# Zero rows written from an on-chip tile, probabilities scaled inside their splits, another order of expert loads and routing

### What is the reference?

```python
x = x + quantised_matmul(layernorm(x), ctx)
x = x + quantised_ffn(layernorm(x))            # w_gate, w_up, w_down: 1376 wide, 4 bit blocks
x = x + cross_attention(layernorm(x), ctx)     # 32 heads, 8 key heads, 128 each
x = x + moe(layernorm(x))

# attention, for each head
scores = einsum(q, k) * scale + attention_mask
attn = softmax(scores)
out = einsum(attn, v) @ o_proj_w.T

# mixture of experts
scores = softmax(xt @ router_w + router_b) + router_bias
# the best 2 of the 4 groups of experts are kept, and of those the best 2 experts
h = silu(xt @ w1 + b1) * (xt @ w2 + b2)        # each expert: 512 -> 128
y += gate[e] * (h @ w3 + b3)
z = silu(xt @ sw1 + sb1) * (xt @ sw2 + sb2) @ sw3 + sb3     # shared, 256 wide
```

### What was edited?

The table of sorted rows is cleared by writes from a zeroed tile in SBUF, issued by SyncE among the first loads, where it was cleared by copies of the weights' zero rows, one beside each of the first 23 weight blocks. GpSimd scales the reciprocal of the softmax sum (128x1) in place of the 128x512 probabilities; ScalarE and VectorE apply that scale while they make the high and low part. The ring of raw expert weights has five buffers for four, all experts but the two shared ones are split by VectorE, and five loads (6 to 10) are issued between the last attention step and the reads of the sorted rows, with none right behind the first four reads. The normalised tokens of the last part have their own buffer; VectorE makes the low parts of their rows; the scaling of biases and router weights is spread over earlier attention steps; the low parts of experts 2 and 3 are made after the shared experts' gates; and the shared experts' products for the last 128 tokens stand behind those for the others.

```diff
 KB = 4
 KW = 4
 WS = FT
-ER = 4
+ER = 5
 SC = 8
-POOL_LOW = (0, 1, 4, 7, 13, 15, 17)
+POOL_LOW = (0, 1)
 
 
 class Chain:
...
                     sp.wait_ge(w_deq, n - RAW + 1)
                 sp.dma_start(raws[n % RAW], ffn_w[:, n]).then_inc(in_raw[n % 2], 16)
 
-
-            blank = ffn_w[F % P:, FT - 1].unsqueeze(0).broadcast_to([P // F_PAD, F_PAD, D])
-            blocks = [xs_d[i * P:(i + 1) * P].bitcast(F32).rearrange("(a b) d -> a b d", b=F_PAD) for i in range(TILES)]
-
             def kw_load(c):
                 if c >= 1:
                     sp.wait_ge(kw_lo, KD * c)
...
                                        wt[:, n % DQ]).then_inc(w_tr[n % DQ], 16)
 
             kw_load(0)
+            def clear(lo, hi):
+                for n in range(lo, hi):
+                    sp.dma_start(xs_d[n * P:(n + 1) * P], blank).then_inc(filled, 16)
+
             for n in range(RAW):
                 ring(n)
+            sp.wait_ge(const_g, 4)
+            clear(0, 8)
             kw_load(1)
+            clear(8, 19)
             ring(RAW)
             kw_load(2)
+            clear(19, TILES)
 
             def turn_k(u):
                 c, m = u // MT, u % MT
...
                 turn_w(n)
                 if n + RAW + 1 < NCH:
                     ring(n + RAW + 1)
-                if n < TILES:
-                    sp.dma_start(blocks[n], blank).then_inc(filled, 16)
                 if n == FT + 1:
                     kw_load(3)
+                if n == NCH - 3:
+                    sp.wait_ge(filled, 16 * TILES)
                 if n in (NCH - 3, NCH - 2):
                     turn_k(n - NCH + 3)
             for u in range(2, MT):
...
             four_turns(HK - 2, False)
             turn_p(HK - 1, 1)
             turn_p(HK - 1, 2)
+            load_experts(5)
+            turn_p(HK - 1, 3)
+            sp.wait_ge(a_y, HK * NT - NT)
             load_experts(4)
-            turn_p(HK - 1, 3)
-            for n in range(5, 9):
+            for n in range(6, 11):
                 load_experts(n)
 
             def x_load(i):
...
             sp.wait_ge(spread_done, 16 * 2 * NT)
             for i in range(XB):
                 x_load(i)
-            for n in range(9, 12):
-                load_experts(n)
 
             for i in range(TILES - XB):
                 x_load(i + XB)
-                if i + 12 < EX:
-                    load_experts(i + 12)
+                if i + 11 < EX:
+                    load_experts(i + 11)
                 if i >= 3:
                     y_store(i - 3)
             for i in range(TILES - XB - 3, TILES):
...
                     piece_low(n, k)
                 for h in range(R):
                     wait_apart(g, a_rd, 4 * u + h + 1, (const_g, 2))
-                    g.tensor_scalar(sc[:, h], sc[:, h], rden[:, h:h + 1], SP, ALU.mult, ALU.mult)\
+                    g.tensor_scalar(rsp[:, h:h + 1], rden[:, h:h + 1], SP, 1.0, ALU.mult, ALU.mult)\
                      .then_inc(a_p, 1)
 
             q_pow(0)
...
                                          xs[t].rearrange("p a b -> p (a b)"), None,
                                          bounds_check=ROWS - 1, oob_is_err=False).then_inc(spread_done, 16)
 
-            expert_scale(4)
-            expert_low(4)
-            rstd(6, 0, NT - 1)
-            expert_scale(7)
-            for t in range(NT - 1):
-                xs_low(t)
-            rstd(7, NT - 1, NT)
-            expert_low(7)
-            xs_low(NT - 1)
+            rstd(6, 0, 2)
+            rstd(7, 2, 3)
+            rstd(8, 3, 4)
             g.wait_ge(filled, 16 * TILES)
             g.wait_ge(r_slot, 1)
             for t in range(NT):
                 spread_rows(t)
-            for n in (13, 15, 17):
-                expert_scale(n)
-                expert_low(n)
             for i in range(YB):
                 g.wait_ge(y_st[i], 16 * ((TILES - 1 - i) // YB + 1))
             for t in range(NT):
...
                 a.wait_ge(a_p, 4 * u + h + 1)
                 if not isinstance(u, int) or u >= 1:
                     a.wait_ge(turned[h], 16 * u)
-                copy(ph[:, h, 0], sc[:, h]).then_inc(a_ph, 1)
+                copy(ph[:, h, 0], sc[:, h], rsp[:, h:h + 1]).then_inc(a_ph, 1)
 
             def piece_high(n, k):
                 a.wait_ge(m_sc, scaled_count(n, k))
...
                 a.activation(sc[:, h], sc[:, h], ACT.Exp, bias=mneg[:, h:h + 1], scale=-1.0,
                              accum_out=den[:, h:h + 1]).then_inc(a_e, 1)
             for h in range(R):
-                if h == 2:
-                    expert_high(2)
-                    o_high(last - 1)
                 p_high(last, h)
+            o_high(last - 1)
+            expert_high(2)
             expert_high(3)
-            expert_high(4)
-            expert_high(5)
 
             def xs_high(t):
                 a.wait_ge(h_nm, NT + t + 1)
-                copy(xs[t][:, 0], xn[:, t]).then_inc(xs_hi, 1)
+                copy(xs[t][:, 0], xe_n[:, t]).then_inc(xs_hi, 1)
 
             def xt_high(t):
                 a.wait_ge(h_ps, NT + t + 1)
...
                 mm = pe.matmul(bank(7)[:, 0:NE], ones[:, :], chosen[:, n // 2, n % 2], start=n == 0, stop=n == 2 * NT - 1)
             mm.then_inc(r_rank, 1)
             earlier(NT - 1).then_inc(r_rank, 1)
-            shared_hidden(1, 1, 0, TOK)
+            shared_hidden(1, 1, 0, TOK - P)
+            for n in range(NS):
+                for i in range(2):
+                    shared_hidden(n, i, TOK - P, TOK)
             pe.wait_ge(gates_ready, 1)
             pe.wait_ge(m_v, 1)
             for t in range(NT):
...
 
             def p_low(u, h):
                 v.wait_ge(a_ph, 4 * u + h + 1)
-                tt(ph[:, h, 1], sc[:, h], ph[:, h, 0], ALU.subtract).then_inc(a_pl, 1)
-
-            def attention_step(j, s):
+                stt(ph[:, h, 1], sc[:, h], rsp[:, h:h + 1], ph[:, h, 0], ALU.mult, ALU.subtract).then_inc(a_pl, 1)
+
+            def attention_step(j, s, beside=None):
                 u, t = 4 * j + s, s % 4
                 more = not isinstance(j, int) or u + 1 < HK * NT
                 if more:
...
                     q_low(u + 1)
                 if isinstance(j, int) and u == 0:
                     tile_low(NT - 1)
-                final = isinstance(j, int) and u == HK * NT - 1
                 for h in range(R):
-                    if final and h == 2:
-                        o_low(u - 1)
                     p_low(u, h)
-                if not final and (not isinstance(j, int) or u >= 1):
+                if not isinstance(j, int) or u >= 1:
                     o_low(u - 1)
 
             q_mean(0)
...
             v.wait_ge(in_mask, 16)
             own.link(ts(flat(mk), flat(mk), SXW, ALU.mult))
             tile_norm(3)
-            for s in range(5):
-                attention_step(0, s)
+            def bias_rows():
+                v.wait_ge(in_mp, 16 * 5)
+                own.mark(v.memset(flat(bias_raw), 0.0))
+                ts(flat(mbs[:, :, :]), flat(mb[:, :, :]), SXW, ALU.mult)
+
+            def bias_columns():
+                own.mark(v.tensor_copy(bias_raw[:, :, 0:NE], mb[:, :, NS:EX]))
+                v.tensor_copy(bias_raw[:, :, 32:32 + NE], mb[:, :, NS:EX]).then_inc(r_ws, 1)
+
+            def out_biases():
+                own.mark(ts(b3[0:NE + 1, 0], b3[0:NE + 1, 0], SXW, ALU.mult))
+
+            def router_scaled():
+                own.mark(ts(flat(rw_raw), flat(rw_raw), SW, ALU.mult))
+                own.mark(v.tensor_reduce(iota, tri, AX.X, ALU.add))
+
+            def router_high():
+                v.tensor_copy(flat(rw[0]), flat(rw_raw)).then_inc(r_ws, 1)
+                own.mark(ts(later_row, iota, -float(P), ALU.mult, float((NE - 1) * P), ALU.add))
+
+            def router_low():
+                v.wait_ge(r_ws, 2)
+                tt(flat(rw[1]), flat(rw_raw), flat(rw[0]), ALU.subtract).then_inc(r_ws, 1)
+
+            attention_step(0, 0)
+            attention_step(0, 1, bias_rows)
+            attention_step(0, 2, bias_columns)
+            attention_step(0, 3, out_biases)
+            attention_step(0, 4, router_scaled)
 
             def four_steps(j):
                 for s in range(1, 5):
                     attention_step(j, s)
             own.loop(1, HK - 1, 4, four_steps)
-            attention_step(HK - 1, 1)
-
-            v.wait_ge(in_mp, 16 * 5)
-            own.mark(v.memset(flat(bias_raw), 0.0))
-            own.link(v.tensor_reduce(iota, tri, AX.X, ALU.add))
-            own.mark(ts(later_row, iota, -float(P), ALU.mult, float((NE - 1) * P), ALU.add))
-            own.link(ts(flat(mbs[:, :, :]), flat(mb[:, :, :]), SXW, ALU.mult))
-            own.link(v.tensor_copy(bias_raw[:, :, 0:NE], mb[:, :, NS:EX]))
-            v.tensor_copy(bias_raw[:, :, 32:32 + NE], mb[:, :, NS:EX]).then_inc(r_ws, 1)
-            own.mark(ts(b3[0:NE + 1, 0], b3[0:NE + 1, 0], SXW, ALU.mult))
-            own.link(ts(flat(rw_raw), flat(rw_raw), SW, ALU.mult))
```

(102 more changed lines are left out.)

### Where does the old version spend its time?

The page is one execution under the profiler, slowest core; times in us unless marked ns, Lnnn a source line. Parts: engine busy times, 40 slices in busy tenths (PEclk is TensorE's granted clock), DMA queues, the critical chain, the costliest instruction groups (busy, mean ns, idle before and its releaser), DMA issues.

```text
span 805.4 us, 12660 instructions
## 1 busy us (share of the span) xinstructions
PE 647.5 (80%) x3432; PEld 316.6 (39%) x3432; DVE 626.9 (78%) x1331; ACT 494.0 (61%) x986; POOL 531.1 (66%) x505
## 2 busy tenths in 40 slices
PE   0595898846395996999999999999999868676870
PEld 0242343312132442444444444444444335254650
DVE  6896687788899678788888888888888876476622
ACT  4564665659757437777777777777777763145430
POOL 1897586887666557788788888888888744405004
PEclk9899999988688898999999999999999988888995
DMA  8326999992434315877766667666645670499944
GB/s 342 103 81 83 188 188 202 178 166 53 92 59 93 123 58 146 179 169 180 181 142 143 149 156 156 156 143 143 143 92 104 109 244 1 138 289 271 218 145 157
DMA packets 231272, 120.12 MB, mean 149 GB/s; under 512 B 213933, under 2 KB 214189, under 8 KB 228286
## 3 DMA queue, kind: packets, MB, share of 16 engines
q1 hardware_dynamic: 229950, 115.42, 63.3%
q0 software_dynamic: 1280, 4.20, 1.6%
HBM read 57.97 MB, written 15.20 MB: 91 GB/s over the span
## 4 chain that ended last, share of the span: by engine, by line
PE 49%; DVE 20%; DMA 9%; issue 8%; POOL 7%; ACT 4%; SPq 2%; POOLq 0%; DVEq 0%; ACTq 0%
PE ps L1166 16%; PE ps L1168 15%; PE ps L1167 15%; DVE arena L1541 5%; DVE arena L1544 4%; DMA arena<-arena 3%; ACT arena L822 3%; DVE arena L1538 2%; DMA y_d<-arena 2%; POOL arena L594 1%; PE ps L1334 1%; DMA arena<-in_moe_w 1%; POOL arena L586 1%; DVE ss L1691 1%; DMA arena<-in_ffn_w 1%
## 5 line engine op out<-in xcount | busy, mean ns | idle before, releaser
L1166 PE MATMUL ps<-arena 128*128 128x512 f16 (+2 forms) x1011 | 360.6, 361 | 74.2 <-DMA arena<-arena 26.0
L1167 PE MATMUL ps<-arena 128*128 128x512 f16 (+2 forms) x1011 | 359.6, 360 | 0.0
L1168 PE MATMUL ps<-arena 128*128 128x512 f16 (+2 forms) x1011 | 358.6, 359 | 0.0
L822 ACT ACTIVATE arena<-arena 128x512 f16<-128x512 f32 (+8 forms) x404 | 249.2, 649 | 88.1 <-POOL arena L767 29.6
L1166 PEld LDWEIGHTS ps<-arena 128*128 128x128 f16 (+1 forms) x1011 | 102.1, 101 | 191.8 <-issue 51.0
L1538 DVE TENSOR_TENSOR arena<-arena 128x512 f16<-128x512 f32 (+3 forms) x163 | 126.6, 807 | 22.5 <-ACT arena L822 22.2
L1168 PEld LDWEIGHTS ps<-arena 128*128 128x128 f16 (+1 forms) x1011 | 102.5, 101 | 102.2 <-issue 9.8
L1167 PEld LDWEIGHTS ps<-arena 128*128 128x128 f16 (+1 forms) x1011 | 102.3, 101 | 90.4 <-issue 7.2
L767 POOL TENSOR_SCALAR arena<-arena,rden 128x512 f32<-128x512 f32 x128 | 114.5, 894 | 16.1 <-DVE rden L1884 6.8
L1044 ACT ACTIVATE arena<-arena,mneg 128x512 f32<-128x512 f32 x124 | 88.6, 715 | 35.1 <-DVE mneg L1864 35.1
L822 ACT ACTIVATE arena<-ps 128x512 f16<-128x512 f32 (+2 forms) x105 | 58.7, 587 | 52.6 <-PE ps L1168 29.5
(11 more groups left out here) (156 smaller groups left out, 722.5 us busy)
## 6 DMA issues: line engine op xcount, KB each, us to landing
arena<-in_moe_w SPq DMA_DIRECT2D x18, 768.0 KB, 5.5
arena<-in_ffn_w SPq DMA_DIRECT2D x33, 256.0 KB, 6.0
arena<-in_wq SPq DMA_DIRECT2D x8, 1024.0 KB, 5.1
arena<-in_wo SPq DMA_DIRECT2D x8, 1024.0 KB, 5.1
xs_d<-in_ffn_w SPq DMA_DIRECT2D x23, 256.0 KB
y_d<-arena SPq DMA_DIRECT2D x23, 256.0 KB, 3.0
arena<-in_kv_w SPq DMA_DIRECT2D x4, 1024.0 KB, 7.6
arena<-arena SPq DMA_TRANSPOSE x177, 3.3
```

The lines of the kernel that those rows point to most:

```text
L822: return a.activation(out_, in_, ACT.Copy, scale=scale, bias=bias)
L1166: pe.matmul(out_, lhs[0], rhs[0], start=first, stop=False)
L1167: pe.matmul(out_, lhs[0], rhs[1], start=False, stop=False)
L1168: return pe.matmul(out_, lhs[1], rhs[0], start=False, stop=last)
```

### What were the times without the change?

| | before |
|---|---|
| time, median of 3 | 806.78 us |
| profiled execution: time, span | 807.26 us, 805.4 us |
| TensorE busy | 647.5 us (80%) |
| VectorE busy | 626.9 us (78%) |
| ScalarE busy | 494.0 us (61%) |
| GpSimd busy | 531.1 us (66%) |
| scaling of the probabilities on GpSimd (L767) | 128 passes, 114.5 us, 894 ns each |
| copies of zero rows (xs_d<-in_ffn_w) | 23 of 256.0 KB |
| expert loads (arena<-in_moe_w) | 18 of 768.0 KB |
| DMA queues, all | 120.12 MB, mean 149 GB/s |

### What did the forecast say?

It took TensorE to bound attention and saturated DMA engines the weight stage; attention 3, weight stage 7, routing 4 and expert loads 6 sum to 20 us of 806.8, giving 787 us, range 774 to 800.

### Did it help?

The kernel now needs 3.1% less time.

The kernel takes 781.02 us (median of 4 runs, 780.68 to 785.89) against 807.39 us before (median of 4): a ratio of 0.9692, 95% interval 0.9648 to 0.9737. That is 26 us less, inside the predicted range of 774 to 800 us.

What follows compares the result with a forecast made beforehand.

Steps and rivals of the forecast that it cites:

- Weight stage: 100 to 160 us, DMA engines saturated (share 1.09): the 23 zero-row copies leave it, 8 us less 1 us.
- The limit put on the gain: Weight stage: TensorE is near its limit, so under half of its 20.5 us wait for transposes is gained, 8 us.
- The 1 us put down for transposes and loads behind late zero writes: Start of the kernel: transposes and loads that now queue behind late clears cost 1 us.
- Attention: Attention steps, bound by TensorE: only the last step gains, 1.54 us of scaling plus small bias and router operations, 3 us.
- Routing: Routing stage: two expert splits on VectorE's chain, one within a piece of 4.39 us, move behind the routing, 4 us.
- Two expert loads ahead of the reads of the sorted rows: Two more 768 KB loads move from a stage with DMA share 0.96 to one with 0.13, 6 us.
- The way to a slower kernel: Reads of routed rows stand behind load 10, which waits for VectorE to split expert 5; chance of slower 0.04.
- The 811 us: Whole kernel's time if load 10 comes 10 us late and the weight stage gains nothing: about 811 us.

### Why was the prediction right, and where it was wrong?

**The main cause.** The largest part that the runs isolate is the clearing of the table, 11 of the 26 us. Each of the 23 DRAM to DRAM copies of zero rows had 4 outer blocks of 32 rows. With nothing beside them such copies moved 102 GB/s, with 26% of the time of the 16 DMA engines and four packets in flight most of the time, while writes of the same size from the zeroed tile moved 402 GB/s at a share of 1.04, with 16 to 19 in flight. The weight loads and transposes of the stage ran beside and behind them: a transpose landed in 5.9 us, and in 3.7 us once the copies were spread. Swapping the two outer dimensions, which leaves source, place and bytes as they were, took the kernel from 807.2 to 796.5 us; against 806.1 us the tile in the old place gave 795.5 us, the tile at the start 795.6 us. The Trainium skill, "DMA: Bandwidth & Descriptors", section "Rules for kernel authors", states the rule: an outermost dimension of fewer than 16, such as a leading broadcast of c copies, keeps the whole DMA on at most c engines. The trace agrees, with c = 4: a share of 0.26. The rest of the gain, about 10 us in the routing and 4 us at the end of attention, is read from traces, and its causes are shown in part only.

**Weight stage, predicted 8 us less 1.** Its direction and source of gain were right, its mechanism was not. The prediction read a DMA share of 1.09 as saturated engines, and took the gain from the copies leaving the stage. They could have stayed: with the dimensions swapped the stage moved more bytes at a lower share (20.27 MB at 78.4% in place of 18.38 MB at 108.3%, over 64 to 170 us), and moved early as they were they made the kernel 14 us slower (820.4 us), since once the queue was full every copy held SyncE for 2.4 us, and the first weight transpose started at 82.4 us in place of 68.0. The limit put on the gain was too low as well: of the 20.5 us for which TensorE waited for transposes it took under half, but the wait fell to 7.0 us after, and to 7.8 us with the dimensions swapped alone, 13 us of 20.5. The 1 us put down for transposes and loads behind late zero writes did not show: the first weight transpose started at 67.28 us, before at 67.99.

**Attention, predicted 3 us for probabilities scaled inside their splits and small operations moved.** Right in place and nearly in size. TensorE is busy without a gap in the middle of the stage in both kernels, so 39 us less of GpSimd's work in 120 us bought nothing there. From the load of the mask to the end of the last transposes, four traces without this part of the change (the kernel before and the three with faster clears) took 355.4 to 357.8 us, mean 357.1; three with it took 352.6 to 353.6, mean 353.0. That is 4 us, and it arises in the last steps: the transposes of the third step from the end start 328 to 329 us behind the mask in all of them. The prediction saw 1.54 us of scaling on the chain that ended last, in the last step. The chain of the kernel before has the four scalings of a step there twice, 2.9 us each time (622.5 to 625.6 and 635.0 to 638.1 us), in the third and the second step from the end; those of the last step (from 642.8 us) are not on it. How the 4 us divide between them and the operations moved was not tried by itself.

**Routing, predicted 4 us from two expert splits taken out of VectorE's way.** Right in kind, too small. From the last attention transposes to the writing of the rows' places it took 32.5 us before and 22.6 us after; in the three kernels with faster clears alone it took 30.1 to 33.0. The two splits themselves took 1.75 and 3.86 us before; the second took 1.74 us when it was put back beside an idle GpSimd. Besides them, two things were not priced. VectorE's norm of the last 128 tokens took 3.31 us before for 0.55 us of work, because GpSimd was splitting an expert at that moment; with one such pass of GpSimd put back it took 2.96 us again. The Trainium skill, "SBUF — State Buffer", section "SBUF: two separate sides", describes the port pair that VectorE and GpSimd share as an exclusive lock that whichever starts first holds for the whole instruction, on VectorE's side for instructions in a two-port mode or with two inputs in SBUF. The trace agrees for the split, which has two inputs in SBUF: it took 3.86 us and ended 1.6 us behind a pass of GpSimd that had begun first, about its 1.75 us alone. The norm ended 0.3 us behind GpSimd's pass both times; that it is of one of these kinds no run here shows. And VectorE sat idle for 3.1 us before it could read the ranks, behind TensorE's products for the shared experts; after, it did not wait there. That the changed order of those products did this was not tried by itself. The two splits and GpSimd's pass, put back together, delayed the places by 3.4 to 5.3 us, so they account for a third to a half of the 10 us.

**Two expert loads ahead of the reads of the sorted rows, predicted 6 us.** This step failed. From the places to the first store of the result it took 108.3 us before and 108.9 us after, and 106.7 to 109.1 us in the four kernels in which only the clearing differed from before. Two loads fewer behind the reads did shorten that part, by 3.7 us against the kernel that had them there again, but the loads ahead went beside the scatter of the rows, and the reads began 2.9 us later. The whole kernel took 783.0 us with them behind and 781.0 us with them ahead, which the intervals do not tell apart. The rest of the 6 us is open: the larger ring of buffers and the splits moved to VectorE changed at the same time and were not tried by themselves. The stage with a DMA share of 0.13 was not idle for this purpose: its end is a chain of eight scatters and reads that wait for them. The way to a slower kernel that the prediction named, reads that wait for load 10, has the right place; but that load was issued within 1 us of the last scatter, and the reads began only 6.3 us behind the end of that scatter, in place of 1.8: what came late was the landing of the scatters. The 811 us put to that case do not follow from the prediction's own terms either: 10 us late and nothing in the weight stage, with the other gains of 3, 4 and 6 us kept, make 804 us.

The forecast of 20 us came near the 26 us partly by luck, since a gain of 6 that did not come was made good by about 4 more in the weight stage, 6 more in the routing and 1 more in attention. How much of the routing's 10 us would reach the end by itself stays open: with the splits and GpSimd's pass put back the kernel took 784.8 us against 781.0, which the intervals do not tell apart.

### What carries over to other kernels?

A DMA share says how long packets took, not how many engines worked: read it beside GB/s, and find a window in which one kind of transfer runs alone. If the rate stands at a fraction of what another transfer of that size gets, look at the outermost dimension before the transfer is moved or replaced; a swap of two dimensions can be the whole fix. Before an expected gain from a stage's free bandwidth is counted, check which transfers stand at its end with something waiting for them, as they will run beside what is moved in: here the reads began 6.3 us behind the end of the last scatter, in place of 1.8.

### What was not expected of the hardware?

- Copies with 4 outer blocks, queued one behind another, did not spread over the 16 engines: 101 to 102 GB/s and a share of 0.25 to 0.26 in the windows that they had to themselves, and each held the issuing engine for 2.4 us once the queue was full.
- The share of packet time went to 1.09 at 189 GB/s where such copies and transposes met; with the dimensions swapped the same window had 0.81 at 201 GB/s, and the tile's writes had 1.04 at 402 GB/s. The share alone does not tell waiting from moving.
- VectorE's instruction of 0.55 us took 2.96 us beside one of GpSimd; the wait is counted as its own busy time, and the idle time shown before it is 0.32 us, that for the reciprocal root.
